# Norm weights applied one stage earlier and norm shifts added by a 32-row matmul; other chunks and VectorE order in attention

### What does this kernel compute?

```python
# x: (8, 2048, 2048); per core one (2048, 2048)
xn = layernorm(x)
zx = xn @ W_in.T                     # v, k: 1024 wide, q: 4096 wide
q, k, v = heads of 128: 32 q heads, 8 kv heads; q, k = rope(q), rope(k)
s = softmax(causal(q @ k.T / sqrt(128))) @ v     # then @ W_out.T
def bitlinear(x, w, b):              # act: rms_norm, then int8 by row maximum
    return einsum(act_quant(rms_norm(x)), ternary(w)) + b
h = gelu(silu(bitlinear(xn, w1, b1)))            # 8192 wide
h = (h - mean) * rsqrt(var + 1e-5) * ln_g + ln_b
g = silu(bitlinear(h, w2, b2))
y = x + s * g
```

### What does the change do?

- The weight ln_g is multiplied onto h on GpSimd in H, one unit at a time, before the store. Stores, the statistics and the waits for a free buffer go by unit, too.
- A splits ln_g and ln_b into three bf16 terms each. In L, a matmul of 32 rows, nine of them used, forms -mean * inv * ln_g + ln_b in `pG`, and one VectorE operation per half step computes h * inv + pG. The norm on ScalarE, the product on GpSimd and the sum on VectorE go away. A step is 128 rows x 2048 columns, and not 32 rows x 8192; row sums need no exchange between partitions. Folding is done every 4 steps, not every 2. The q matmuls start 4 steps late.
- In F, rows of 9 to 12 blocks are cut as 8 and the rest. A rest of at most 4 blocks has both heads in one piece, so that 640 pieces become 576. VectorE copies `pAV` out before the next row maximum. The ternary conversion of w2 is split in halves that keep away from the ends of w2 units, and at the start of a w2 unit the attention matmuls come first.

```diff
+        v.wait_ge(S("a_gb"), 32)
+        v.tensor_copy(gtm[0][:], gbt[:])
+        v.drain()
+        v.tensor_sub(gbr[:], gbt[:], gtm[0][:])
+        v.drain()
+        v.tensor_copy(gtm[1][:], gbr[:])
+        v.drain()
+        v.tensor_sub(gbr[:], gbr[:], gtm[1][:])
+        v.drain()
+        v.tensor_copy(gtm[2][:], gbr[:]).then_inc(S("a_gt"), 1)
         for i in range(NT):
...
-        def stats(b):
-            v.wait_ge(S("h_gl"), 4 * (b + 1))
-            for i in range(4):
-                u = 4 * b + i
-                bp, qt = u // NT, u % NT
-                for nb in range(2):
-                    k = (qt * 16 + bp * 2 + nb) * 6
-                    v.bn_stats(hst[:, k:k + 6],
-                               abuf[b % 2][:, i * 1024 + nb * 512:
-                                           i * 1024 + (nb + 1) * 512])
+        def stats(u):
+            bp, qt = u // NT, u % NT
+            b, i = u // 4, u % 4
+            v.wait_ge(S("h_gl"), u + 1)
+            for nb in range(2):
+                k = (qt * 16 + bp * 2 + nb) * 6
+                ins = v.bn_stats(hst[:, k:k + 6],
+                                 abuf[b % 2][:, i * 1024 + nb * 512:
+                                             i * 1024 + (nb + 1) * 512])
+            ins.then_inc(S("h_bs"), 1)
...
-            if i == 0 and b >= 2:
-                v.wait_ge(S(f"h_st{b % 2}"), 16 * (b // 2))
-                v.drain()
+            if b >= 2:
+                v.wait_ge(S(f"h_st{b % 2}_{i}"), 16 * (b // 2))
...
-            if i == 3 and b >= 1:
-                stats(b - 1)
-            if i % 2 == 1 and m < 64:
+            if i in (1, 2) and b >= 1:
+                stats(4 * b - 6 + 2 * i)
+                stats(4 * b - 5 + 2 * i)
+            if i % 2 == 0 and m < 64:
...
+        v.wait_ge(S("h_inv"), 1)
+        v.scalar_tensor_tensor(mres[:, 0:16], mv[:, 0:16], -1.0,
+                               mv[:, 16:32], ALU.mult, ALU.mult)
+        v.drain()
...
-        def h_store(b):
-            bp, qg = b // 4, b % 4
-            g.wait_ge(S("h_gl"), 4 * (b + 1))
-            g.dma_start(out=h_sc[4 * qg:4 * qg + 4, :,
-                                 bp * 1024:(bp + 1) * 1024].rearrange(
-                                     "q p o -> p q o"),
-                        in_=abuf[b % 2][:].rearrange("p (q o) -> p q o", q=4)
-                        ).then_inc(S(f"h_st{b % 2}"), 16)
+        def weigh(u):
+            bp, b, i = u // NT, u // 4, u % 4
+            a = abuf[b % 2][:, i * 1024:(i + 1) * 1024]
+            if u % NT == 0:
+                g.wait_ge(S(f"h_g{bp % 2}"), 16 * (bp // 2 + 1))
+            g.wait_ge(S("h_bs"), u + 1)
+            g.tensor_mul(a, a, gbc[bp % 2][:]).then_inc(S("h_hg"), 1)
+
+        def h_store(u):
+            bp, qt = u // NT, u % NT
+            b, i = u // 4, u % 4
+            g.wait_ge(S("h_hg"), u + 1)
+            g.dma_start(out=h_sc[qt, :, bp * 1024:(bp + 1) * 1024],
+                        in_=abuf[b % 2][:, i * 1024:(i + 1) * 1024]
+                        ).then_inc(S(f"h_st{b % 2}_{i}"), 16)
...
+    LEAD = 4
+    NSLOT = NS + 7
...
-                        in_=h_sc[k // 4, (k % 4) * 32:(k % 4 + 1) * 32, :]
-                        .rearrange("t (h o) -> (t h) o", h=4)
-                        ).then_inc(S(f"l_h{k % 5}"), 16)
+            qt, h = k // 4, k % 4
+            if k >= 8:
+                s.wait_ge(S("l_q8"), k - 7)
+            s.dma_start(out=ga[k % 8][:],
+                        in_=h_sc[qt, :, h * 2048:(h + 1) * 2048]
+                        ).then_inc(S(f"l_h{k % 8}"), 16)
...
+        def terms(k, half):
+            qt, h = k // 4, k % 4
+            if k == 0 and half == 0:
+                t.wait_ge(S("l_g9"), 256)
+            if k % 8 == 0 and half == 0:
+                t.wait_ge(S("l_m9"), k // 32 + 1)
+            if 2 * k + half >= 1:
+                t.wait_ge(S("l_y"), 2 * k + half)
+            for nb in range(2):
+                o0 = half * 1024 + nb * 512
+                ins = t.matmul(pG[:, nb * 512:(nb + 1) * 512],
+                               m9[32 * h:32 * h + 32,
+                                  qt * 128:(qt + 1) * 128],
+                               g9[32 * h:32 * h + 32, o0:o0 + 512],
+                               start=True, stop=True)
+            ins.then_inc(S("l_tm"), 1)
+
         def turn(k):
...
+        t.wait_ge(S("l_a9"), 1)
+        for j in range(2):
+            for q in range(8):
+                qt = 8 * j + q
+                ins = t.transpose(pT[j][:, q * 128:(q + 1) * 128],
+                                  x2p[3][:, qt * 128:(qt + 1) * 128],
+                                  identb[:])
+            ins.then_inc(S("l_t9"), 1)
+        t.wait_ge(S("l_m9"), 2)
+        for sl in range(NSLOT):
+            u = sl - LEAD
             b, tb = u // 4, u % 4
+            if sl < NS:
+                terms(sl, 0)
             for lh in range(2):
+                if 0 <= u < NQ:
+                    if lh == 0:
...
+                    if lh == 1:
+                        ins.then_inc(S("l_qmm"), 1)
+                if lh == 0 and sl < NS:
+                    terms(sl, 1)
+            if 0 <= sl - 5 < NS:
+                turn(sl - 5)
...
-        def affine(k):
-            a = ga[k % 5]
-            v.wait_ge(S("l_mul"), k + 1)
-            v.tensor_tensor(a[:], a[:], gb2[1][:], ALU.add
-                            ).then_inc(S("l_y"), 1)
...
+        def shift(k, half):
+            qt = k // 4
+            a = ga[k % 8][:, half * 1024:(half + 1) * 1024]
+            if half == 0:
+                v.wait_ge(S(f"l_h{k % 8}"), 16 * (k // 8 + 1))
+            v.wait_ge(S("l_tm"), 2 * k + half + 1)
+            v.scalar_tensor_tensor(a, a, mv[:, 16 + qt:17 + qt], pG[:],
+                                   ALU.mult, ALU.add
+                                   ).then_inc(S("l_y"), 1)
 
...
+        v.memset(g9[:], 0.0).then_inc(S("l_z9"), 1)
+        a9 = x2p[3][:].rearrange("p (q h r) -> p q h r", q=NT, h=4)
+        v.memset(x2p[3][:], 0.0)
+        v.drain()
+        for j, m in enumerate((0, 0, 0, 1, 1, 2)):
+            v.tensor_copy(a9[:, :, :, j],
+                          mtm[:, m * 16:(m + 1) * 16].unsqueeze(2)
+                          .broadcast_to([128, NT, 4]))
+        v.memset(a9[:, :, :, 6:9], 1.0).then_inc(S("l_a9"), 1)
+        for sl in range(NSLOT):
+            u = sl - LEAD - 1
+            if sl < NS:
+                shift(sl, 0)
+            if sl % 4 == 0 and 4 <= sl <= NS:
+                fold(sl // 4 - 1)
+            if 0 <= u < NQ:
+                rope(u, 0)
+                rope(u, 1)
+            if sl < NS:
+                shift(sl, 1)
+            if sl % 4 == 0 and 4 <= sl <= NS:
+                scales(sl // 4 - 1)
+            if sl < NS:
+                peak(sl)
...
-        def norm(k):
-            qt, th = k // 4, k % 4
-            s.wait_ge(S(f"l_h{k % 5}"), 16 * (k // 5 + 1))
-            s.activation(ga[k % 5][:], ga[k % 5][:], AF.Identity,
-                         scale=mv2[:, th * 32 + 16 + qt:th * 32 + 17 + qt],
-                         bias=nm2[:, th * 16 + qt:th * 16 + qt + 1]
-                         ).then_inc(S("l_zn"), 1)
...
+        for j in range(2):
+            s.wait_ge(S("l_t9"), j + 1)
+            s.copy(m9[:, j * 1024:(j + 1) * 1024], pT[j][:]
+                   ).then_inc(S("l_m9"), 1)
+        for sl in range(NSLOT + 3):
+            if 0 <= sl - 6 < NS:
+                turned(sl - 6)
+            if sl % 4 == 0 and 4 <= sl <= NS:
+                rsq(sl // 4 - 1)
+            if sl < NS:
+                s.drain()
+                square(sl)
+            if 0 <= sl - 4 < NS:
+                quant(sl - 4)
...
-        def weigh(k):
-            g.wait_ge(S("l_zn"), k + 1)
-            g.tensor_mul(ga[k % 5][:], ga[k % 5][:], gb2[0][:]
-                         ).then_inc(S("l_mul"), 1)
...
-                    k1 = max(4, nk - 8)
-                    chunks = [(0, nk - k1), (nk - k1, k1)]
+                    chunks = [(0, 8), (8, nk - 8)]
                 for c, (k0, kn) in enumerate(chunks):
-                    for hs in ([(0, 1)] if nk <= 4 else [(0,), (1,)]):
+                    for hs in ([(0, 1)] if kn <= 4 else [(0,), (1,)]):
                         pieces.append((kvh, qt, pair, c, hs, k0, kn,
...
+    def clear_of(x):
+        while x in mu_at or x - 1 in mu_at or x + 1 in mu_at:
+            x += 1
+        return x
+
+    tern_of = {}
+    for db in range(1, 4):
         a = db_start[db - 1] + 3
-        b = db_start[db] - 6
-        return a + (b - a) * c // 16
-
-    tern_of = {}
-    for j in range(48):
-        tern_of.setdefault(tern_at(j), []).append(j)
+        b = db_start[db] - 12
+        x = a
+        for c in range(16):
+            j = 16 * (db - 1) + c
+            for half in range(2):
+                x = clear_of(max(x + 1, a + (b - a) * (2 * c + half) // 32))
+                tern_of.setdefault(2 * x + half, []).append(j)
```

(168 more changed lines are left out.)

219 lines of the change are left out of this document (74 added, 145 removed).

### Where does the old version spend its time?

One profiled execution on the slowest core, in us unless ns is written; L12 is line 12 of the kernel. 1 busy time (PEld: TensorE's weight loads), 2 busy tenths in 40 slices (PEclk: granted clock), 3 DMA queues, 4 the chain that ended last, 5 costly groups with the idle time before them and its releaser, 6 DMA issues.

```text
span 4645.2 us, 69469 instructions; the slowest of 8 cores (4590.0 to 4645.2 us)
## 1 busy us (share of the span) xinstructions
PE 3855.9 (83%) x22532; PEld 1995.0 (43%) x22532; DVE 2696.9 (58%) x4020; ACT 2261.8 (49%) x3205; POOL 1205.8 (26%) x994
## 2 busy tenths in 40 slices
PE   1677799999983777777498898889988989979999
PEld 1333344444431333333255555555555555544444
DVE  3562455455473788888376667766666656651221
ACT  3763255555332677777355555545555555540100
POOL 0233000000011788888122222222222222220100
PEclk9898899999997888888799999999999999999999
DMA  9995977876465656565655555545655465439653
GB/s 236 308 309 187 304 259 253 258 261 243 155 232 153 200 175 203 186 188 177 209 171 182 173 171 174 185 169 165 187 173 172 140 170 159 134 95 270 166 152 100
DMA packets 228911, 906.06 MB, mean 195 GB/s; under 512 B 48688, under 2 KB 89920, under 8 KB 166736
## 3 DMA queue, kind: packets, MB, share of 16 engines
q1 hardware_dynamic: 185552, 729.58, 49.4%
q0 software_dynamic: 43008, 172.04, 12.4%
HBM read 745.74 MB, written 197.71 MB: 203 GB/s over the span
## 4 chain that ended last, share of the span: by engine, by line
PE 60%; DVE 11%; DMA 8%; issue 6%; DVEq 5%; POOL 3%; ACTq 3%; SPq 2%; ACT 1%; POOLq 0%; another core or an unknown queue 0%
PE pM L1395 16%; PE pF L652 16%; PE pO L1684 10%; PE pAV L1373 5%; PE pS L1336 4%; PE pTp L1354 4%; PE pQ L904 2%; DMA wch<-w 2%; DMA w1c<-w 2%; DVE nmx L1429 2%; POOL ga L1094 2%; PE pV L449 2%; PE pK L468 1%; ACTq L1034 1%; DVE gst L955 1%
## 5 line engine op out<-in xcount | busy, mean ns | idle before, releaser
L1395 PE MATMUL pM<-w2b,x2q 128*128 128x512 fp8e4 x4096 | 1083.8, 385 | 110.8 <-DVE mz L1507 94.5
L652 PE MATMUL pF<-w1b,xq1b 128*128 128x512 fp8e4 x4096 | 904.7, 384 | 82.4 <-DVE w1b L676 38.6
L1559 ACT ACTIVATE Pp<-pS,nmx 128x1024 bf16<-128x1024 f32 (+7 forms) x768 | 664.2, 866 | 596.1 <-DVE nmx L1429 514.2
L1429 DVE TENSOR_REDUCE nmx<-pS 128x1 f32<-128x1024 f32 (+4 forms) x640 | 636.3, 995 | 542.9 <-PE pS L1341 328.2
L904 PE MATMUL pQ<-xnr,wqb 128*128 128x512 bf16 x2048 | 517.9, 417 | 244.7 <-DVE rqb L983 165.5
L652 PEld LDWEIGHTS pF<-w1b,xq1b 128*128 128x128 bf16 x4096 | 403.7, 99 | 582.2 <-issue 112.3
L1395 PEld LDWEIGHTS pM<-w2b,x2q 128*128 128x128 bf16 x4096 | 375.9, 99 | 371.5 <-issue 136.4
L1684 PE MATMUL pO<-wob,at 128*128 128x512 bf16 x2048 | 444.5, 380 | 30.3 <-DMA at<-at_sc 30.3
L904 PEld LDWEIGHTS pQ<-xnr,wqb 128*128 128x128 bf16 x2048 | 212.7, 106 | 527.0 <-issue 337.4
L1579 ACT COPY PT<-pTp 128x1024 bf16<-128x1024 bf16 (+3 forms) x320 | 265.6, 830 | 306.2 <-PE pTp L1354 305.5
L1614 POOL TENSOR_TENSOR otm<-oev,rbc 128x512 f32<-128x512 f32 x128 | 168.1, 1313 | 927.1 <-DMA rbc<-r_sc 791.9
(11 more groups left out here) (147 smaller groups left out, 4850.3 us busy)
## 6 DMA issues: line engine op xcount, KB each, us to landing
wch<-w SPq DMA_DIRECT2D x192, 1024.0 KB, 8.5
x2q<-xq_sc SPq DMA_DIRECT2D x64, 2048.0 KB, 10.3
w1c<-w SPq DMA_DIRECT2D x64, 1024.0 KB, 11.8
h_sc<-abuf POOLq DMA_DIRECT2D x32, 2048.0 KB, 15.6
ga<-h_sc SPq DMA_DIRECT2D x64, 1024.0 KB, 5.9
rbc<-r_sc SPq DMA_DIRECT2D x128, 512.0 KB, 4.8
xq_sc<-x2st SPq DMA_DIRECT2D x16, 2048.0 KB, 7.3
xld<-x SPq DMA_DIRECT2D x16, 1024.0 KB, 10.8
```

The costliest lines, as they stand in the source:

```text
L652: ins = t.matmul(pF[u % 4][:, nb * 512:(nb + 1) * 512], xq1b[:, qt * D + dc * 128: qt * D + (dc + 1) * 128], w1b[bp % 2][:, dc * 1024 + nb ...
L1395: ins = t.matmul(pM[:], x2q[u % 2][:, oc * 128:(oc + 1) * 128], w2b[db % 2][:, oc * 512:(oc + 1) * 512], start=(oc == 0), stop=(oc == NOC ...
L1429: v.tensor_reduce(nmx[w % 4][:, o:o + 1], pS[n % 2][:, 0:cols], AX.X, ALU.max, negate=True).then_inc(S("f_mx"), 1)
L1559: ins = s.activation(Pp[n % 3][:, i * 512:i * 512 + cols], pS[n % 2][:, i * 512:i * 512 + cols], AF.Exp, bias=nmx[w % 4][:, o:o + 1], accu ...
```

### What were the times without the change?

| stretch (us) | TensorE busy | VectorE busy | ScalarE busy | GpSimd busy | granted clock |
|---|---|---|---|---|---|
| 540 to 1500, mostly H | 856.31 | 486.74 | 458.71 | 40.88 | 0.95 |
| 1500 to 2120, L | 457.86 | 538.48 | 425.59 | 492.82 | 0.87 |
| 2120 to 4040, mostly F | 1664.98 | 1266.43 | 1009.50 | 489.82 | 0.96 |
| 4040 to 4645, O | 558.31 | 165.60 | 109.55 | 73.79 | 0.97 |

### What was expected?

The prediction took VectorE to set L's pace and TensorE to bound F and H. Terms of -90 (L), -90 (F) and +13 (H and the weight split) gave about -167, hence 4490 us, range 4405 to 4580.

### Did it help?

Run time went down by 7.0%.

The ratio of after to before is 0.9296, interval 0.9223 to 0.9369: 4326.5 and 4353.54 us, in the mean 4340 us, against a median of 4664.37 us. The profiled execution took 4326.5 us, before 4646.79 us.

What follows compares the result with a forecast made beforehand.

Steps and rivals of the forecast that it cites:

- L: -90 predicted: In L, 64 steps go from 714 to 589 us; extra short slots give back about 35, so L gains 90.
- 9.7 us of TensorE for a step: In L, TensorE's matmuls, transposes and new matmuls need 9.7 us a step, less at a higher clock; 9.2 us taken.
- the seven extra short slots: In L, seven added short slots give back about 35 us of what the shorter steps save.
- Attention: -90 predicted: In F, 105 us of TensorE's waits vanish and part returns as waits for the row maximum: net gain 90 us.
- the term for the waits: In F, two thirds of TensorE's waits for `pM` (88.0 us) and `pAV` (72.7 us) vanish, 105 us.
- 64 fewer pieces matter little on TensorE: In F, cutting 64 pieces changes little on TensorE, since its columns stay the same; no size given.
- H: +10 predicted with its tail: In H, interference from GpSimd's 128 products and the longer tail before the barrier cost 10 us.
- The rival of the forecast: In H, GpSimd's product slows VectorE and holds buffers; 128 units lose 2 us each, 256 us, giving 4750; slower: 0.05.
- A: +3 predicted: In A, at the start, the split of the weights costs about 3 us more.

### Why was the prediction wrong?

The forecast was 4490 us, 4405 to 4580; measured were about 4340 us (0.9296 of the kernel before), below the range. The direction was right. Attention (F) was mis-sized by half, H was given the wrong sign, and in L the number came out while two of its terms did not.

**The main cause of the outcome** is that VectorE now reaches the buffers TensorE waits for in time: in attention for 186 us of gain and in H for 52 us. L, with the gaps on both sides of it, gave 87 us; no kernel undid the change there, so its account rests on the traces alone. In attention, putting VectorE's copy of `pAV` back behind the next row maximum cost 60 us (TensorE's wait for it 35.4 to 93.4 us), cutting the rows as before cost 52 us, putting the whole ternary conversion back at its old places 37 us, letting w2 matmuls go first again at a unit's start 7 us. From the other side, the copy's place alone took 81 us off the old kernel's attention and the new cut (64 fewer pieces) alone 53 us.

**L: -90 predicted, -87 measured with the gaps on both sides, in part by luck.** What was argued rightly: GpSimd's product of 4.5 us and VectorE's sum of 2.88 us left the chain, the new VectorE operation takes 1.275 us per 1024 columns where 1.28 was assumed, and TensorE became the fullest engine. The forecast summed 9.7 us of TensorE for a step and took 9.2 us, hoping for a faster clock. TensorE was in fact busy 571.4 us in 64 steps, 8.9 us each, at a granted clock of 0.93 against 0.88 before. But the step took 620.2 / 64 = 9.7 us, since 0.8 us per step are waits that the forecast had no term for: TensorE waited 54.0 us for VectorE in the `pG` matmuls, in 11 pauses of up to 7.0 us. VectorE stood behind GpSimd's additions (99.1 us) and these behind stores of q to memory (418.3 us), whose buffer has two places; a store landed after 5.8 us in the median, before after 2.9 us. So the steps gained 88 us and not 125. In return the seven extra short slots, priced at 35 us, cost almost nothing: the gap ahead of the q matmuls grew by 8.5 us and the gap behind them shrank by 7.7 us. The two misses cancel.

**Attention: -90 predicted, -186 measured.** The step that failed is the term for the waits: that two thirds of 161 us for `pM` and `pAV` vanish, less what comes back as waits for the row maximum. Waits for `pM` fell from 94.5 to 3.2 us, almost all of them, those for `pAV` from 76.7 to 35.4 us and those of the scores for the exponent from 23.1 to 7.2 us: 148 us, and nothing came back. And waits were not the whole price: TensorE's busy time fell by 43 us more (1692.89 to 1649.87 us on a core with all records) for the same matmuls, as the granted clock rose from 0.97 to 0.99 with fewer pauses. An estimate from the traces: the clock accounts for up to 27 us (the lost share of it, 0.027 of 1900 us against 0.014 of 1714 us), and some 100 fewer pauses for about 17 us, since the last matmul ahead of a pause counts 379 ns where the starts otherwise lie 216 ns apart. The second miss is that 64 fewer pieces matter little on TensorE, whose columns stay the same: true for its columns, wrong for the time. Each piece is one more round from TensorE over VectorE and ScalarE and back, and the cut with 64 fewer rounds was worth 52 us when undone and 53 us when done alone, though VectorE's busy time in attention stayed at about 1250 us.

**H: +10 predicted with its tail, -52 measured in the matmuls, about +8 behind them.** The forecast looked only at what the product on GpSimd adds. It noted that VectorE is busy half the time, gave its order no term and passed over the 38.6 us for which TensorE waited for converted w1, in the profile page's line for the H matmuls. The conversion stood behind four units of statistics and came 2.8 us late at the end of six blocks and 13.7 us late at the last. Moving it one unit ahead in the old kernel, with nothing else changed in H, brought H from 951.9 to 900.3 us, all that the full change brought (899.6). Loading the row of b1 early removed waits of 106.7 us on VectorE, the longest 23.3 us, and gave H only 11 us: there are four `pF` buffers of about 7 us of matmuls each, and TensorE had waited only 4.3 us for an eviction. The rival of the forecast, that the product on GpSimd would slow VectorE and hold up H by 256 us, came about in its first half only: the product is 2357 ns long, as assumed (2.3 us), and some of VectorE's conversions did get slower, but in all of H TensorE waited only 6.9 us for converted weights.

**A: +3 predicted, +7 measured.** A small term, right in sign.

### What carries over to other kernels?

Judge a half-idle engine by when it reaches each buffer another engine waits for, not by its busy share: here one conversion moved by one unit was worth 51 us, and one copy moved ahead of one row maximum 60 to 81 us, with no work removed. What a pause of TensorE costs beyond its own length depends on how many others there are. Taken out of the kernel before, at a granted clock of 0.97, some 60 us of waits for `pAV` were worth 81 us; put back into the kernel after, at 0.99, 58 us of them cost 60 us. A long wait of a helper engine, such as 106.7 us for a row, can be nearly free when buffers cover it; a pause of 2.75 us right at TensorE is not. And a number that comes out does not bear out its terms: the 90 us of L were two misses of some 35 us each that cancelled.

### What did the runs show of the hardware that was not expected?

**A product on GpSimd slows some VectorE operations and not others.** H after, from 520 us on, groups by shape (busy us, mean ns):

```profile
L840 POOL TENSOR_TENSOR abuf<-abuf,gbc 128x1024 f32<-128x1024 f32 x128 | 301.6, 2357 | 441.0 <-DVE hst L738 439.0
L754 DVE SCALAR_TENSOR_TENSOR abuf<-pF,c1c,b1b 128x1024 f32<-128x1024 f32 x127 | 162.4, 1280 | 259.0 <-PE pF L691 259.0
L738 DVE BATCH_NORM_STATS2 hst<-abuf 128x6 f32<-128x512 f32 x256 | 157.5, 678 | 3.7 <-ACT abuf L815 3.7
...
L715 DVE TENSOR_SCALAR w1b<-w 128x2048 fp8e4<-128x2048 int8 x56 | 125.4, 2240 | 5.3
...
L712 DVE TENSOR_SCALAR w<-wch,w1s 128x2048 int8<-128x2048 f32 x56 | 107.3, 1915 | 20.7 <-DMA wch<-w 20.5 <-issue 0.2
```

Before, the same two conversions took 1231 and 1274 ns (L676 and L673); they now take 2240 and 1915 ns. The means are mixes: of all 64 conversions to fp8 in this stage, the 25 that overlapped a product took 3497 ns and the other 39 took 1227 ns, so the slow ones are longer by 2270 ns, almost a whole product. The statistics (677 to 678 ns) and the eviction (1282 to 1280 ns) did not change. In L the reverse happened: GpSimd's second addition of the rotation took 3320 ns beside the old VectorE sum of two SBUF tensors and takes 1270 ns beside the new operation, which reads one SBUF tensor and `pG`. The Trainium skill says, in "GPSIMD Engine Reference", section "Specifications", that the SBUF interfaces are shared with VectorE and contended by its instructions in a 2-port mode or with two SBUF inputs; the runs agree with the part on two SBUF inputs by the 3320 and 1270 ns, and no run here says in which mode the conversions ran. It cost little here: in all of H, TensorE waited 6.9 us for converted weights.

**A matmul of 32 rows takes as long as one of 128, and the switch between the two costs extra.** The `pG` matmuls of L after, beside the q matmuls (duration min/median/max in ns, first to last start in us):

```profile
L959 PE MATMUL pG<-g,m x256: 372/384/629, 1445.1 to 2066.6; 32*128 32x512 bf16 x128
```

```profile
L1001 PE MATMUL pQ<-xnr,wqb x1993: 379/379/634, 1469.8 to 2099.6; 128*128 128x512 bf16 x200
```

The medians are 384 and 379 ns. The Trainium skill, "TensorE: Matmul & The Clock Gate", section "Why this matters for your kernels", says that a single matmul of 32 rows takes the time of one of 128 and that the gain lies in several running side by side; this trace agrees with the first half, and no run here tried the second. The starts show one thing more. At the full clock, from one q matmul to the next they lie 216 ns apart, from one `pG` matmul to the next 226 ns, but from a q matmul to a `pG` matmul 312 ns and back 307 ns (medians of one core). So a pair of `pG` matmuls takes 0.63 us out of the stream where two q matmuls take 0.43 us, and two pairs a step come to 1.3 us of TensorE's 8.9 us.

What stays open: 30 of the 186 us of attention are not in the sum of the four parts undone singly (156 us), so that the parts overlap in ways that were not run; what a piece costs was not measured apart from its size; the split of the 43 us of busy time between clock and pauses is an estimate; and no kernel tried L with one of its parts undone, or with a third buffer for the stores of q.
